# Last token group of a fused attention and feed-forward kernel: feed-forward units on the partitions, moments by products with ones

## The chip, the cores and the metric

The kernel runs on one core of one Trainium2 chip. The metric is the device time of one execution in microseconds, the median of several runs. Before the change it is 126.93 us (3 runs, 126.89 to 126.98).

## What is computed

Eight images and eight texts make 1536 tokens of 256 values. Images are cut into patches and multiplied by a weight, texts come as they are. Then comes a spiking attention block, which the change does not touch, and a feed-forward block, which it does. Cut to that block, the reference is:

```python
def _L0_ffn_ref(x, W_fc, ln_w, ln_b, W_proj):
    h = jnp.einsum('btd,hd->bth', x, absmean(W_fc))
    h = jax.nn.gelu(h, approximate=False)
    h = layernorm(h, ln_w, ln_b)
    return jnp.einsum('bth,dh->btd', h, absmean(W_proj))
...
h = h + _L0_ffn_ref(_layernorm(h, axis=-1), ...)
```

`absmean` makes the weights ternary (-1, 0, 1). The hidden width is 1024, and `layernorm` takes mean and variance of each token over its 1024 hidden units.

## The kernel before

The program writes out the instruction stream of each engine by hand: TensorE (PE), ScalarE (ACT), VectorE (DVE), GpSimd (POOL) and SyncE (SP, which issues all DMAs). Each stream runs in its written order, and semaphores order the streams against each other. The 1536 tokens are 12 tiles of 128 tokens in three groups of four tiles, worked on in the order 1, 2, 0 (`GROUP_ORDER`); s = 0, 1, 2 is the place in this order, so the "last group" (s = 2) holds the image tokens. fp32 accuracy in the products comes from splitting one operand into a high part (`_hi`, fp32r) and a low part (`_lo`), with two products each.

In the feed-forward block a tile goes through these steps.

- The second norm: DVE finds mean and variance; POOL subtracts the mean (`second_norm_scale`, L928) and takes the -1/2 power of the variance (`norm_rstd`, L931). PE transposes the tile (`transpose_x2`, L463), ACT copies the high part (L765) and DVE makes the low part (L1061).
- `up` (L585, L594): tokens are the stationary operand and the ternary up weight the moving one, so the result has tokens on the partitions and 1024 units in two PSUM banks. ACT's `gelu` (L808) takes both banks in one instruction and scales by `norm_rstd` of the token.
- Statistics: `g_statistics` (DVE, L1127, L1130) reads the 1024 hidden values of a token tile in two BN_STATS and one aggregate; after a group's last tile it makes `g_var` (L1135), POOL's `g_rsqrt` (L948) the reciprocal deviation `g_rstd`.
- `gT` (PE, L442): `gT_pair(s, i)` transposes two chunks of 128 hidden units of all four tiles, 8 transposes. ACT's `g_hi` (L814) multiplies by `ln_w` into the high part, DVE's `g_lo` (L1142) makes the low part.
- `down(s, i)` (PE, L436): 16 products for one tile, over 8 chunks and high and low part. It waits for all 8 low parts of its group.
- `finish` (DVE, L1150) multiplies the result by `g_rstd` and adds the residual; SP stores the tile. Before it, the mean has to be taken out: POOL's `subtract_mean` (L962 to L973) does this for s = 0 and 1, DVE's `subtract_last_mean` (L1157, L1162) for s = 2, both after `shift_h2` (POOL, L956).

The end of PE's order, in which the change lies, is:

```python
up_tile(2, 0)
for i in range(GROUP_TILES):
    gT_pair(1, i)
    if i + 1 < GROUP_TILES: up_tile(2, i + 1)
    down(0, i)
gT_pair(2, 0)
for i in range(GROUP_TILES):
    if i + 1 < GROUP_TILES: gT_pair(2, i + 1)
    down(1, i)
for i in range(GROUP_TILES): down(2, i)
```

DVE in the same stretch does `g_lo(1, i)`, one to two `g_statistics` (tiles 6 to 10, by `STATISTICS_AFTER`) and `finish(0, i)` for each i, then `g_lo(2, i)`, the statistics of tile 11 and `finish(1, i)`, then `subtract_last_mean` and four `finish(2, i)`. ACT alternates `g_hi(1, i)` with `gelu(2, i + 1)` and ends with `g_hi(2, i)`. PSUM banks are handed on by `bank_uses`; a product into a bank waits until its former content was read.

Of the kernel before, what the change touches and what calls it, by code (L numbers as in the profile page):

```python
# [22 lines left out]
P = 128  # L23
# [24 lines left out]
STATISTICS_AFTER = (((3,), (4,), (), (5,)), ((6, 7), (8,), (9,), (10,)), ((11,), (), (), ()))  # L48
# [6 lines left out]
def bank_uses():  # L55
# [96 lines left out]
    gT(image, 0)  # L152
    for i in range(GROUP_TILES):
        if i + 1 < GROUP_TILES:
            gT(image, i + 1, (0, 4, 0)[i])
        use(("down", GROUP_TILES * second + i), (6, 7, 2, 3)[i])
    for i in range(GROUP_TILES):
        use(("down", GROUP_TILES * image + i), (6, 7, 4, 5)[i])
# [3 lines left out]
def block(  # L162
# [6 lines left out]
    with ExitStack() as ctx:  # L169
# [41 lines left out]
        w_qkv_hi, _, _ = place("w_qkv_hi", [P, DIM_CHUNKS, 3 * DIM], fp32r)  # L211
        w_qkv_lo, _, _ = place("w_qkv_lo", [P, DIM_CHUNKS, 3 * DIM], fp32r)
        w_up, _, _ = place("w_up", [P, DIM_CHUNKS * HIDDEN])
# [4 lines left out]
        down_abs, _, _ = place("down_abs", [P, HIDDEN_CHUNKS * DIM], fp32, at_xn)  # L218
        squares, _, _ = place("squares", [P, P + HALF])
# [27 lines left out]
        g_var, _, _ = place("g_var", [P, TILES])  # L247
        g_rstd, _, _ = place("g_rstd", [P, TILES])
# [82 lines left out]
        g_var_ready, g_rstd_ready = sem("g_var_ready"), sem("g_rstd_ready")  # L331
        gT_hi_ready, gT_lo_ready = sem("gT_hi_ready"), sem("gT_lo_ready")
# [10 lines left out]
        def was_read(what):  # L343
# [19 lines left out]
            if kind == "rows":  # L363
                return rows_ready, 1
            if kind == "mix":
                return att_lo_ready, ATT_ORDER.index(tuple(at)) + 1
# [60 lines left out]
        def _(pe):  # L427
# [168 lines left out]

            def gT(s, c):
# [3 lines left out]
            def down_pairs(s, i, c):  # L601
                w = down_sign[:, DIM * c:DIM * (c + 1)]
                at = slice(P * i, P * (i + 1))
                return [(gT_hi[s % 2][:, c, at], w), (gT_lo[s % 2][:, c, at], w)]
# [123 lines left out]
            up_tile(2, 0)  # L728
            for i in range(GROUP_TILES):
                gT_pair(1, i)  # L730
                if i + 1 < GROUP_TILES:
                    up_tile(2, i + 1)
                down(0, i)
            gT_pair(2, 0)
            for i in range(GROUP_TILES):
                if i + 1 < GROUP_TILES:
                    gT_pair(2, i + 1)
                down(1, i)
            for i in range(GROUP_TILES):
                down(2, i)  # L740


        @blk.scalar
        def _(act):
# [53 lines left out]
            def gelu(s, i):  # L798
# [4 lines left out]
                if s >= 2:  # L803

                    act.wait_ge(gT_lo_ready, HIDDEN_CHUNKS * (s - 1))
                    act.wait_ge(g_moment, GROUP_TILES * (s - 2) + i + 1)
# [4 lines left out]

            def g_hi(s, i):
                for c in (2 * i, 2 * i + 1):
                    act.activation(gT_hi[s % 2][:, c, :], full(("gT", c, order[s])), ACT.Copy, scale=ln_w[:, c:c + 1])\  # L814
# [81 lines left out]
            gelu(2, 0)  # L896
            for i in range(GROUP_TILES):
                g_hi(1, i)
                if i + 1 < GROUP_TILES:
                    gelu(2, i + 1)  # L900
            for i in range(GROUP_TILES):
                g_hi(2, i)
# [3 lines left out]
        def _(pool):  # L906
# [11 lines left out]
            def second_norm_scale(pair):  # L918
# [7 lines left out]
                if pair > 1:  # L926
# [5 lines left out]
                    .then_inc(norm_rstd_ready, 1)  # L932

# [85 lines left out]
        def _(dve):  # L1019
# [117 lines left out]

            def g_lo(s, i):
                for c in (2 * i, 2 * i + 1):
                    dve.wait_ge(gT_hi_ready, HIDDEN_CHUNKS * s + c + 1)  # L1140
                    what = ("gT", c, order[s])
                    dve.scalar_tensor_tensor(gT_lo[s % 2][:, c, :], psum[:, BANK[what], :], ln_w[:, c:c + 1],  # L1142
                                             gT_hi[s % 2][:, c, :].bitcast(fp32), ALU.mult, ALU.subtract)\
# [134 lines left out]
            for s in range(GROUPS):  # L1278
                for i in range(GROUP_TILES):
                    g_lo(s, i)  # L1280
                    for n in STATISTICS_AFTER[s][i]:
                        g_statistics(n // GROUP_TILES, n % GROUP_TILES)
                    if s == 0 and i == 1:
                        x2_lo(4)
                        x2_lo(5)
                    if s == 1:
                        finish(0, i)
                    if s == 2 and i:
# [61 lines left out]
```

## Time and profile before

| | us |
|---|---|
| median of 3 runs | 126.93 |
| time of the profiled execution | 127.07 |
| its span in the profile | 125.3 |
| PE busy | 121.2 (97%) |
| DVE busy | 97.2 (78%) |
| ACT busy | 73.2 (58%) |
| POOL busy | 57.7 (46%) |

The span runs from the first to the last event that the profiler recorded; the execution's own time holds 1.8 us more around it. Busy shares are means over the whole span. Which engine sets the end of a stretch is read from the chain of work that ended last, which goes back from the last instruction to whatever released it.

### The profile page before, as it was taken

The numbers are of one execution on the slowest core, as the hardware profiler recorded it, in microseconds if no ns is written. First come the engines' busy times: TensorE is split into PE (matmuls) and PEld (weight loads), VectorE is DVE, ScalarE is ACT, GpSimd is POOL, SyncE is SP. The second block draws the span as 40 slices with busy tenths as digits, with TensorE's granted clock in tenths as the row PEclk, the third lists the DMA queues.
The fourth block names the chain that finished last, engine by engine and source line by source line (L and its number), as shares of the span: only waits on it lengthen the run. The fifth ranks groups of instructions, "written<-read, shape, count | busy, mean of one in ns | idle before, by whom it ended". The sixth has DMA issues, their size and how long they took to land.

```text
span 125.3 us, 2541 instructions
## 1 busy us (share of the span) xinstructions
PE 121.2 (97%) x966; PEld 106.0 (85%) x966; DVE 97.2 (78%) x237; ACT 73.2 (58%) x115; POOL 57.7 (46%) x81
## 2 busy tenths in 40 slices
PE   7998999999999999999999999999999999999991
PEld 7976887888888797889987778888899899999990
DVE  0028698998969985769899999998899959995621
ACT  4001949999999367798247568886944647440000
POOL 1004303012110537179859999598939896300000
PEclk9999999999999999999999999999999999999999
DMA  4999993012000030000000000000001111012212
GB/s 124 297 391 399 409 415 137 5 40 46 0 0 3 5 83 6 0 0 5 0 0 0 0 0 8 0 3 0 5 0 42 42 42 31 16 55 71 84 50 81
DMA packets 4620, 9.06 MB, mean 72 GB/s; under 512 B 640, under 2 KB 2688, under 8 KB 4352
## 3 DMA queue, kind: packets, MB, share of 16 engines
q1 hardware_dynamic: 4608, 8.90, 20.3%
q8 instruction: 8, 0.13, 0.5%
q14 instruction: 4, 0.03, 0.1%
HBM read 6.80 MB, written 1.57 MB: 67 GB/s over the span
## 4 chain that ended last, share of the span: by engine, by line
PE 88%; DMA 7%; SPq 2%; DVE 0%; issue 0%; DVEq 0%
PE psum L436 20%; PE psum L496 18%; PE psum L442 11%; PE psum L585 9%; PE psum L594 9%; DMA embed<-embed_in 7%; PE psum L624 3%; PE psum L564 3%; PE psum L538 3%; PE psum L569 3%; PE psum L451 2%; PE psum L565 2%; PE psum L463 2%; PE psum L514 2%; SPq L388 1%; PE psum L523 1%
## 5 line engine op out<-in xcount | busy, mean ns | idle before, releaser
L436 PE MATMUL psum<-down_sign,gT_hi 128*128 128x256 f32 x96 | 23.6, 286 | 0.0
L436 PE MATMUL psum<-down_sign,gT_lo 128*128 128x256 f32 x96 | 23.3, 283 | 0.0
L814 ACT ACTIVATE gT_hi<-psum,columns 128x512 fp32r<-128x512 f32 x24 | 15.1, 688 | 7.8 <-PE psum L442 7.8
L436 PEld LDWEIGHTS psum<-down_sign,gT_lo 128*128 128x128 f32 x96 | 18.4, 191 | 0.1
L436 PEld LDWEIGHTS psum<-down_sign,gT_hi 128*128 128x128 f32 x96 | 18.3, 191 | 0.1
L1142 DVE SCALAR_TENSOR_TENSOR gT_lo<-psum,columns,gT_hi 128x512 fp32r<-128x512 f32 x24 | 16.9, 744 | 1.6 <-ACT gT_hi L814 1.5
L808 ACT ACTIVATE g<-psum,norm_rstd 128x1024 f32<-128x1024 f32 x12 | 13.4, 1115 | 6.1 <-PE psum L594 5.7
L1127 DVE BATCH_NORM_STATS2 g_stats<-g 128x6 f32<-128x512 f32 x24 | 15.2, 674 | 0.0
L772 ACT ACTIVATE act_qkv<-psum,bn_shift,bn_slope 128x512 f32<-128x512 f32 x18 | 12.7, 777 | 3.1 <-DVE bn_shift L1102 3.1
L1028 DVE BATCH_NORM_STATS2 norm_stats<-h 128x6 f32<-128x256 f32 x20 | 7.3, 413 | 9.0 <-DMA h<-text_in 8.9
L585 PE MATMUL psum<-up_sign,x2T_hi 128*128 128x512 f32 x48 | 13.9, 411 | 0.0
L1068 DVE BATCH_NORM_STATS2 bn_stats<-psum 128x6 f32<-128x512 f32 x18 | 12.1, 691 | 1.9 <-PE psum L496 1.9
L594 PE MATMUL psum<-up_sign,x2T_low 128*128 128x512 f32 x48 | 13.2, 396 | 0.0
L496 PE MATMUL psum<-xnT_hi,w_qkv_hi 128*128 128x512 f32 x32 | 13.1, 410 | 0.0
L442 PE MATMUL psum<-squares,g 128*128 128x128 f32 x96 | 12.6, 274 | 0.0
L496 PE MATMUL psum<-xnT_lo,w_qkv_hi 128*128 128x512 f32 x32 | 12.5, 392 | 0.0
L496 PE MATMUL psum<-xnT_hi,w_qkv_lo 128*128 128x512 f32 x32 | 12.5, 390 | 0.0
L936 POOL TENSOR_TENSOR bn_rstd<-bn_var,minus_half 128x1 f32<-128x1 f32 x6 | 4.0, 674 | 17.0 <-DVE bn_var L1078 17.0
L624 PE MATMUL psum<-embed 128*128 128x256 f32 x48 | 11.3, 385 | 0.5 <-DMA embed<-embed_in 0.5
L442 PEld LDWEIGHTS psum<-squares,g 128*128 128x128 f32 x96 | 10.7, 140 | 0.8 <-DVE x2T_low L1061 0.3
L624 PEld LDWEIGHTS psum<-embed 128*128 128x128 f32 x48 | 8.7, 190 | 2.4 <-DMA embed<-embed_in 1.3
L594 PEld LDWEIGHTS psum<-up_sign,x2T_low 128*128 128x128 f32 x48 | 8.9, 188 | 2.2 <-DVE x2T_low L1061 0.3
(110 smaller groups left out, 246.3 us busy)
## 6 DMA issues: line engine op xcount, KB each, us to landing
embed<-embed_in SPq DMA_DIRECT2D x6, 384.0 KB, 6.3
out<-h SPq DMA_DIRECT2D x12, 128.0 KB, 1.7
h<-text_in SPq DMA_DIRECT2D x2, 512.0 KB, 7.1
w_up<-w_up_in SPq DMA_DIRECT2D x1, 1024.0 KB, 9.6
w_down<-w_down_in SPq DMA_DIRECT2D x1, 1024.0 KB, 11.6
w_qkv<-w_qkv_in SPq DMA_DIRECT2D x1, 512.0 KB, 8.4
w_qkv<-w_qkv_in SPq DMA_DIRECT2D x1, 256.0 KB, 7.7
w_proj<-w_proj_in SPq DMA_DIRECT2D x1, 256.0 KB, 11.7
```

The costliest lines, as they stand in the source:

```text
L436: last = pe.matmul(dst, stationary, moving, start=(i == 0), stop=(i == len(pairs) - 1))
L442: last = pe.transpose(bank[:, P * i:P * (i + 1)], source, identity)
L496: last = pe.matmul(bank, stationary, moving, start=(i == 0), stop=(i == len(pairs) - 1))
L585: pe.matmul(bank, x2T_hi[:, k, at], w, start=(k == 0), stop=False)
L594: last = pe.matmul(bank, x2T_low[:, k, at], w, start=False, stop=(k == DIM_CHUNKS - 1))
L624: last = pe.matmul(psum[:, BANK[("embed", t)], 0:DIM], embed[:, f, P * t:P * (t + 1)], embed[:, f, GROUP:GROUP + DIM], start=(f == 0), sto ...
L772: act.activation(act_qkv[:, j, cols(group)], psum[:, BANK[what], :], ACT.Sigmoid, bias=bn_shift[:, j:j + 1], scale=bn_slope[:, j:j + 1])\
L808: act.activation(g[:, GROUP_TILES * (s % 2) + i, :], psum[:, bank:bank + 2, :], ACT.Gelu, scale=norm_rstd[:, 1, t:t + 1])\
L814: act.activation(gT_hi[s % 2][:, c, :], full(("gT", c, order[s])), ACT.Copy, scale=ln_w[:, c:c + 1])\
L1068: dve.bn_stats(bn_stats[:, j, 6 * group:6 * (group + 1)], full(("qkv", m, c, group)))\
L1127: dve.bn_stats(g_stats[:, t, half, :], g[:, GROUP_TILES * (s % 2) + i, 512 * half:512 * (half + 1)])\
L1142: dve.scalar_tensor_tensor(gT_lo[s % 2][:, c, :], psum[:, BANK[what], :], ln_w[:, c:c + 1], gT_hi[s % 2][:, c, :].bitcast(fp32), ALU.mult, ...
```

## The change

For the last group only, the up product is turned around: a chunk of 128 rows of the ternary weight is stationary, the 512 tokens of the group are the moving operand (`up_by_hidden`), so hidden units come out on the partitions, as `down` needs them. The eight `gT` transposes per pair of the last group (32 in all) are gone, and ACT and DVE make high and low parts from `g` in SBUF (`hi_by_hidden`, `lo_by_hidden`) and no longer from PSUM. Since a token's units now lie across partitions, `g_statistics` of the last group is replaced: ACT squares `g`, DVE adds the four blocks of `g` and of its squares (three additions of 1024 columns each, and one of 512 each), PE multiplies both sums by a column of ones (`sums_by_token`, behind the first `down(2, 0)`) and DVE makes mean and variance from that (`moments_of_sums`). `norm_rstd` of the last group is multiplied into its tokens by POOL ahead of the transposes, and no longer by `gelu`. The statistics of tiles 6 and 7 stay behind `g_lo(1, 0)`. The low parts of the last group share memory with those of the first.

```diff
-STATISTICS_AFTER = (((3,), (4,), (), (5,)), ((6, 7), (8,), (9,), (10,)), ((11,), (), (), ()))
+STATISTICS_AFTER = ((3,), (4,), (), (5,))
+CHUNKS_APART = HIDDEN // (2 * P)
+SUMS_BEHIND = 0
...
+            def up_by_hidden(j):
+                what = ("up", GROUP_TILES * order[2] + j)
+                claim(what)
+                claim(("up2", what[1]))
+                pe.wait_ge(xT_hi_ready, DIM_CHUNKS * GROUPS + PAIRS)
+                for i in range(2):
+                    for k in range(DIM_CHUNKS):
+                        w = up_sign[:, HIDDEN * k + P * (2 * j + i):HIDDEN * k + P * (2 * j + i + 1)]
+                        pe.matmul(psum[:, BANK[what] + i, :], w, x2T_hi[:, k, cols(order[2])], start=(k == 0), stop=False)
...
+            def sums_by_token():
+                bank = claim(("sums",))
+                pe.wait_ge(g_sum_ready, CHUNKS_APART)
+                pe.wait_ge(square_sum_ready, CHUNKS_APART)
+                for q, total in enumerate((g_sum, square_sum)):
+                    for i in range(GROUP_TILES):
+                        last = pe.matmul(bank[:, GROUP_TILES * q + i:GROUP_TILES * q + i + 1], total[:, P * i:P * (i + 1)],
+                                         ones[:, 0:1], start=True, stop=True)
...
             for i in range(GROUP_TILES):
                 gT_pair(1, i)
                 if i + 1 < GROUP_TILES:
-                    up_tile(2, i + 1)
+                    up_by_hidden(i + 1)
                 down(0, i)
-            gT_pair(2, 0)
             for i in range(GROUP_TILES):
-                if i + 1 < GROUP_TILES:
-                    gT_pair(2, i + 1)
                 down(1, i)
             for i in range(GROUP_TILES):
                 down(2, i)
+                if i == SUMS_BEHIND:
+                    sums_by_token()
...
+            gelu_by_hidden(0)
+            g_hi(1, 0)
+            gelu_by_hidden(1)
+            g_hi(1, 1)
+            gelu_by_hidden(2)
+            square_by_hidden(0)
+            g_hi(1, 2)
+            square_by_hidden(1)
+            gelu_by_hidden(3)
+            g_hi(1, 3)
+            square_by_hidden(2)
+            for c in range(HIDDEN_CHUNKS // 2):
+                hi_by_hidden(c)
+            square_by_hidden(3)
+            for c in range(HIDDEN_CHUNKS // 2, HIDDEN_CHUNKS):
+                hi_by_hidden(c)
...
                 pool.tensor_tensor(norm_rstd[:, 1, ts], norm_var[:, 1, ts], minus_half[:, 0:2], ALU.pow)\
                     .then_inc(norm_rstd_ready, 1)
+                if pair > 3:
+                    pool.wait_ge(norm_rstd_ready, GROUPS + pair + 1)
+                    for t in range(first_tile(pair), first_tile(pair) + 2):
+                        pool.tensor_scalar(xn[:, t, :], h[:, t, :], norm_moments[:, 1, t, 0:1],
+                                           norm_rstd[:, 1, t:t + 1], ALU.subtract, ALU.mult).then_inc(xn2_ready[pair], 1)
...
+            def add_to_sum(j):
+                dve.wait_ge(g_ready, 2 * GROUP_TILES + j + 1)
+                if j > 1:
+                    dve.wait_ge(g_sum_ready, j - 1)
+                dve.tensor_tensor(g_sum[:, :], g[:, 0, :] if j == 1 else g_sum[:, :], g[:, j, :], ALU.add)\
+                    .then_inc(g_sum_ready, 1)
...
+            def lo_by_hidden(c):
+                dve.wait_ge(gT_hi_ready, 2 * HIDDEN_CHUNKS + c + 1)
+                dve.scalar_tensor_tensor(gT_lo[2][:, c, :], g[:, c // 2, GROUP * (c % 2):GROUP * (c % 2 + 1)], ln_w[:, c:c + 1],
+                                         gT_hi[2][:, c, :].bitcast(fp32), ALU.mult, ALU.subtract)\
+                    .then_inc(gT_lo_ready, 1)
...
+            g_lo(1, 0)
+            g_statistics(1, 2)
+            g_statistics(1, 3)
+            finish(0, 0)
+            g_lo(1, 1)
+            finish(0, 1)
+            add_to_sum(1)
+            g_lo(1, 2)
+            add_to_sum(2)
+            finish(0, 2)
+            add_to_square_sum(1)
+            g_lo(1, 3)
+            finish(0, 3)
+            add_to_sum(3)
+            for c in range(2):
+                lo_by_hidden(c)
+            add_to_square_sum(2)
+            for c in range(2, 4):
+                lo_by_hidden(c)
+            finish(1, 0)
+            add_halves(g_sum, g_sum_ready)
+            lo_by_hidden(4)
+            add_to_square_sum(3)
+            lo_by_hidden(5)
+            finish(1, 1)
+            lo_by_hidden(6)
+            lo_by_hidden(7)
+            add_halves(square_sum, square_sum_ready)
+            finish(1, 2)
+            finish(1, 3)
+            sums = full(("sums",))
+            moments_of_sums(sums[:, 0:GROUP_TILES], sums[:, GROUP_TILES:2 * GROUP_TILES], GROUP_TILES * image, GROUP_TILES, 0)
             subtract_last_mean()
```

## Rows read from the trace of the kernel before

**Rows 1.** The page, busy us, share of the span and instructions per engine

```profile
PE 121.2 (97%) x966; PEld 106.0 (85%) x966; DVE 97.2 (78%) x237; ACT 73.2 (58%) x115; POOL 57.7 (46%) x81
```

**Rows 2.** Chain that ended last, its end: start us, us, what

```profile
94.43 1.91 PE psum L436 x16
...
101.84 1.91 PE psum L436 x16
103.75 1.75 PE psum L442 x16
...
111.06 11.52 PE psum L436 x96
...
122.67 0.48 DVE h L1150
```

**Rows 3.** Timeline of DVE in the last stretch: start us, us, line, operation

```profile
94.24 1.40 DVE L1142 SCALAR_TENSOR_TENSOR gT_lo<-psum,columns,gT_hi 128x512 fp32r<-128x512 f32 x2
...
101.08 0.48 DVE L1150 SCALAR_TENSOR_TENSOR h<-psum,g_rstd,h 128x256 f32<-128x256 f32 x1 [0.69 <-PE psum L436]
...
111.66 1.40 DVE L1142 SCALAR_TENSOR_TENSOR gT_lo<-psum,columns,gT_hi 128x512 fp32r<-128x512 f32 x2
...
115.58 1.68 DVE L1162 SCALAR_TENSOR_TENSOR h<-rows,g_mean_slope,h 128x256 f32<-128x256 f32 x4
```

**Rows 4.** DVE operations like the new ones: groups by line and form

```profile
L1142 DVE SCALAR_TENSOR_TENSOR gT_lo<-psum,columns,gT_hi 128x512 fp32r<-128x512 f32 x24 | 16.9, 744 | 1.6 <-ACT gT_hi L814 1.5
```

**Rows 5.** DVE operations with both tensors in SBUF: timeline of DVE

```profile
39.95 1.28 DVE L1090 SCALAR_TENSOR_TENSOR down_sign<-down_abs,thresholds,down_sign 128x1024 fp32r<-128x1024 f32 x1
...
52.95 1.28 DVE L1232 SCALAR_TENSOR_TENSOR act_qkv<-act_qkv 128x512 f32<-128x512 f32 x2
```

**Rows 6.** ACT in the last stretch: timeline, idle time and releaser in brackets

```profile
99.14 1.11 ACT L808 ACTIVATE g<-psum,norm_rstd 128x1024 f32<-128x1024 f32 x1 [1.06 <-PE psum L594]
101.44 1.27 ACT L814 ACTIVATE gT_hi<-psum,columns 128x512 fp32r<-128x512 f32 x2 [1.19 <-PE psum L442]
```

**Rows 7.** A transpose that waited for DVE: DVE's timeline

```profile
80.43 1.40 DVE L1142 SCALAR_TENSOR_TENSOR gT_lo<-psum,columns,gT_hi 128x512 fp32r<-128x512 f32 x2
```

**Rows 8.** The chain around the same wait, and the transposes ahead of it

```profile
80.56 0.88 PE psum L463 x8
...
81.89 0.65 PE psum L442 x4
```

**Rows 9.** The chain, one product of a 128x128 fp32 operand with few columns

```profile
32.33 0.12 PE psum L655 x2
```

**Rows 10.** POOL's small operation on bn_rstd: duration ns min, median, max

```profile
L936 POOL TENSOR_TENSOR bn_rstd<-bn_var,minus_half x6: 538/550/936, 26.9 to 50.8; 128x1 f32<-128x1 f32 x6
```

**Rows 11.** DVE beside POOL, DVE first: DVE's and POOL's timelines

```profile
43.42 0.68 DVE L1225 TENSOR_TENSOR w_proj_lo<-w_proj,w_proj_hi 128x512 fp32r<-128x512 f32 x1
...
43.58 0.93 POOL L936 TENSOR_TENSOR bn_rstd<-bn_var,minus_half 128x1 f32<-128x1 f32 x1 [0.84 <-DVE bn_var L1078]
```

**Rows 12.** DVE beside POOL, POOL first: POOL's and DVE's timelines

```profile
59.98 0.82 POOL L931 TENSOR_TENSOR norm_rstd<-norm_var,minus_half 128x2 f32<-128x2 f32 x1 [0.43 <-DVE norm_var L1036]
...
60.15 0.60 DVE L1256 TENSOR_SCALAR xn<-h,norm_moments 128x256 f32<-128x256 f32 x2
```

**Rows 13.** POOL's timeline, second norm of the last pair and the last stretch

```profile
75.70 0.72 POOL L931 TENSOR_TENSOR norm_rstd<-norm_var,minus_half 128x2 f32<-128x2 f32 x1
...
97.25 0.93 POOL L970 TENSOR_SCALAR row_term<-rows,g_mean_slope 128x256 f32<-128x256 f32 x1
98.26 0.75 POOL L973 TENSOR_TENSOR h<-h,row_term 128x256 f32<-128x256 f32 x1
...
102.65 2.81 POOL L956 TENSOR_TENSOR h<-h,rows 128x256 f32<-128x256 f32 x4
...
108.40 1.04 POOL L948 TENSOR_TENSOR g_rstd<-g_var,minus_half 128x4 f32<-128x4 f32 x1 [2.94 <-DVE g_var L1135]
```

**Rows 14.** PE's first products after the start: PE's timeline

```profile
0.87 3.21 PE L617 MATMUL psum<-minus_half 128*128 128x128 f32 x14 [0.87 <-POOL minus_half L907]
```

More of the change, by code:

```diff
@@ L218, in block @@
         down_abs, _, _ = place("down_abs", [P, HIDDEN_CHUNKS * DIM], fp32, at_xn)
+        part, _, _ = place("gT_hi2", [P, HIDDEN_CHUNKS, GROUP], fp32r, at_w_up)
+        gT_hi.append(part)
+        gT_lo.append(gT_lo[0])
+        g_square, _, after = place("g_square", [P, 2, 2 * GROUP], fp32, at_w_qkv)
+        square_sum, _, after = place("square_sum", [P, 2 * GROUP], fp32, after)
+        assert after <= at_w_up
+        after = at_xn + 2 * HIDDEN_CHUNKS * GROUP * floats
+        g_sum, _, after = place("g_sum", [P, 2 * GROUP], fp32, after)
+        assert after <= at_xnT_lo + DIM_CHUNKS * TOKENS * floats
         squares, _, _ = place("squares", [P, P + HALF])
@@ L364, in was_read @@
                 return rows_ready, 1
+            if kind == "sums":
+                return g_var_ready, 3
             if kind == "mix":
@@ L595, in up @@
                     last.then_inc(bank_full[BANK[("up", t)] + half], 1)
+            def up_by_hidden(j):
[7 more added lines that the diff above has]
+                        pe.matmul(psum[:, BANK[what] + i, :], w, x2T_hi[:, k, cols(order[2])], start=(k == 0), stop=False)
+                pe.wait_ge(xT_lo_ready, DIM_CHUNKS * GROUPS + PAIRS)
+                for i in range(2):
+                    for k in range(DIM_CHUNKS):
+                        w = up_sign[:, HIDDEN * k + P * (2 * j + i):HIDDEN * k + P * (2 * j + i + 1)]
+                        last = pe.matmul(psum[:, BANK[what] + i, :], w, x2T_low[:, k, cols(order[2])], start=False,
+                                         stop=(k == DIM_CHUNKS - 1))
+                    last.then_inc(bank_full[BANK[what] + i], 1)
+            def sums_by_token():
[6 more added lines that the diff above has]
+                                         ones[:, 0:1], start=True, stop=True)
+                last.then_inc(bank_full[BANK[("sums",)]], 1)
             def gT(s, c):
@@ L1276, in _ @@
             x2_lo(3)
[L1278 to L1288, printed above, removed]
-                        finish(1, i - 1)
-            finish(1, GROUP_TILES - 1)
+            for i in range(GROUP_TILES):
+                g_lo(0, i)
+                for n in STATISTICS_AFTER[i]:
+                    g_statistics(n // GROUP_TILES, n % GROUP_TILES)
+                if i == 1:
+                    x2_lo(4)
+                    x2_lo(5)
+            g_lo(1, 0)
[30 more added lines that the diff above has]
+            moments_of_sums(sums[:, 0:GROUP_TILES], sums[:, GROUP_TILES:2 * GROUP_TILES], GROUP_TILES * image, GROUP_TILES, 0)
             subtract_last_mean()
```

73 lines of the change are left out of this document (52 added, 21 removed).

## The prediction, made before the result was known

> **What bounds the kernel now.** I read the busy times first: PE works 97% of the span, no other engine above 78% [rows 1]. Then the end of the chain of waits: from 94.43 to 122.58 us it is PE alone, without a gap, and only the last `finish` stands behind it [rows 2]. So the kernel is bound by PE, and less work on PE would be a gain, but only until another engine is late. The third view, DVE's timeline, says how soon that is. DVE ends the last low part, which all four `down(2, i)` wait for, at 111.66 + 1.40 = 113.06 us [rows 3]. PE gets to `down(2, 0)` in the middle of its last 11.52 us: six `down` stand in it, 1.92 each, two of them for s = 1, so at 114.90 [rows 2]. DVE is ahead of PE by 1.84 us, which is less than what the change takes from PE.
>
> **What PE loses and gains.** Out go 32 transposes: 16 took 1.75 us [rows 2], so 3.50 us, all on the chain. The turned up product has as many products of the same shape (8 of 128x128 by 512 columns a tile), so I price it at nothing. In come the sums: 8 products with an fp32 operand of 128x128 and one column. One such product with two columns took 0.12 us [rows 9], so 0.96; I take 1.0. The bounds are 0.9 and, at a transpose's 0.109 for each of the 16 instructions that 8 fp32 products make, 1.75. Alone this gives 2.5 us less.
>
> **Does PE still find its low parts ready?** That is DVE's sum, and I lay it out in time. Prices by start to start, in a run where each overlaps its successor by 0.08 us:
> - low part of 512 columns: 0.66 (two in 1.40, one 0.744) [rows 3, 4]. It takes a pointer scalar. The new one reads both tensors from SBUF, still with the pointer. Two operations on 512 columns, both in SBUF and without pointer, took 1.28, so 0.60 each [rows 5]. I take 0.66; bounds 0.60 and 0.70.
> - addition of 1024 columns: the operation of 1024 with pointer took 1.28, so 1.20 in a run [rows 5]; less 0.06 for the pointer, 1.14. Bounds 1.08 and 1.20. Addition of 512: 0.60.
> - `finish`: 0.40 (0.48 less the overlap) [rows 3].
>
> Up to `g_lo(1, 1)` DVE's work is the same as before; that ends at 94.24 + 2 x 0.66 = 95.56 [rows 3]. PE's too, up to `down(0, 3)` at 103.75 [rows 2].
> `finish(0, 1)` must wait for `down(0, 1)`, which ends at 94.43 + 1.91 = 96.34 [rows 2], and starts 0.09 later, the distance of the last `finish` from PE's end at 122.58: 96.43 to 96.83. Addition 1 to 97.97, `g_lo(1, 2)` to 99.29, addition 2 to 100.43. `finish(0, 2)` comes at 101.08, as before [rows 3], to 101.48; squares 1 to 102.62; `g_lo(1, 3)` to 103.94, its last result at 103.28 + 0.74 = 104.02. Then `finish(0, 3)` 104.34, addition 3 105.48, low parts 0 and 1 106.80, squares 2 107.94, low parts 2 and 3 109.26, `finish(1, 0)` 109.66, halves 110.26, low part 4 110.92, squares 3 112.06, low part 5 112.72, `finish(1, 1)` 113.12, low part 6 113.78, low part 7 with its result at 113.78 + 0.74 = **114.52**.
> DVE is thus 1.46 us later than before, because six additions of 1024 and one of 512 weigh more than the statistics of four tiles did, and PE wants the result earlier.
>
> PE restarts late: a transpose that waited for a low part ended at 80.43 + 1.40 = 81.83 began at 81.89, and its four took 0.65 where four take 0.44 [rows 2, 7, 8]. So 0.06 + 0.21 = 0.27 is lost at each wait. `down(1, 0)` waits for `g_lo(1, 3)`: 104.02 + 0.27 + 1.91 = 106.20, the three after it to 111.93. `down(2, 0)` starts at 114.52 + 0.27 = 114.79, after **2.9 us** in which PE does nothing, and ends at 116.70. Sums to 117.70, three `down` to 123.43, last `finish` at 123.52 where it was at 122.67 [rows 2]. **The sum is +0.85 us**: 3.5 taken away, 1.0 added, 0.54 and 2.86 lost in two waits, 0.05 of roundings.
>
> **Is that last `finish` ready?** It is behind moments, power, `g_mean_slope` and `subtract_last_mean`. From 117.70: five small DVE operations on 4 columns, an estimated 0.2 each, half of a `finish` of 256; POOL's power 1.04 [rows 13] and 0.1 to hand over; four shifts 1.68 [rows 3]; three `finish` 1.2. That makes 122.7, some 0.8 before it is wanted. The moments hang on PE, so they cost nothing as long as the sums are behind `down(2, 0)`. The first three stores now come 0.40 apart and end their issue before the fourth.
>
> **ACT.** Squares (1024 columns, as long as a `gelu`, 1.11) and high parts from SBUF (0.63 at most, half of 1.27) [rows 6]: square 0 and 1 fall into the waits of over 1 us ahead of `g_hi` and `gelu` that ACT has [rows 6]; square 2 follows `g_hi(1, 3)`, 102.71 to 103.8, high part 0 at 104.4, 1 at 105.1, before DVE wants them at 105.48. The last high part is there by 110. Nothing, unless ACT is a microsecond slower than this.
>
> **POOL's second norm.** For pairs 4 and 5 the power (0.72) goes ahead of the scaled subtraction; the last such result moves from 75.70 to 76.4 [rows 13], and PE transposes at 80.56 [rows 8]. Covered by 4 us.
>
> **The shared path of DVE and POOL.** The added DVE operations read two tensors from SBUF. Where DVE did that with POOL behind it, POOL suffered: its power on one column took 0.93 instead of 0.55, ending when the DVE operation was over, and DVE's operation took its usual 0.68 [rows 10, 11]. POOL has at 97.25 some 8 us of work left, up to 102.65 + 2.81 = 105.46 [rows 13], and it is not wanted before 118, so delays of POOL are free; its results for `finish(1, 0)` to `(1, 3)` are wanted from 109 on. What DVE does when POOL was first is shown once: POOL's power began at 59.98, DVE's subtraction at 60.15, and two of these took 0.60, with POOL's 0.82 stretched from 0.72 [rows 12, 13]. DVE did not wait. So I price it at nothing, but that POOL operation read two columns only; the upper bound is the second rival.
> The Trainium skill, page "SBUF — State Buffer", section "Who interferes with whom", has it that a VectorE instruction with two SBUF inputs contends with a GpSimd instruction that reads SBUF, and that whoever issues first blocks the other fully. With the trace this agrees where DVE was first (0.93 for 0.55) and not at 60.15 us; by the page the sum would be that of the second rival.
>
> **The rivals.**
> 1. *DVE is late (forecast).* +0.85 on the median of 126.93 is 127.78; the profiled execution, at 127.07, stands 0.14 above that median, and I count from the median. Low parts at 0.60 and additions at 1.08 (four of them count, those behind 101.48) take 0.72 off, sums at 1.75 and the dear prices add 1.3: 127.0 to 129.1.
> 2. *DVE waits for POOL.* Addition 1, addition 2, squares 1 and addition 3 each meet a POOL operation of 0.75 to 0.93 under way [rows 13]. If DVE waits only when it enters a run of such operations, the waits left after its idle time are 0.65 up to addition 3 and 0.34 twice behind `finish(1, 0)` and `(1, 1)`: +1.3, 129.1. If every meeting lets a POOL operation through, ten of them, +4.2: 132.0. For it: rows 11 show that the path is shared. Against: rows 12.
> 3. *The additions run at double rate.* The subtraction of 256 columns at 60.15 took 0.26 from start to start where `finish` of the same width takes 0.40 [rows 3, 12]; so DVE can read SBUF faster. At 0.60 instead of 1.14 the four additions behind 101.48 save 2.16 us, with the first wait of PE gone and the second down to some 0.5: about 125.4, faster than before. It decides from an addition of about 0.9 downwards. Against: 0.60 for 512 columns with two SBUF operands [rows 5] is no double rate.
> 4. *TensorE's clock falls in the gap.* The first 14 products, 128 columns, took 3.21 us, 0.229 each, against 0.109 for a transpose of as many columns: 1.2 instead of 2.4 GHz, after an idle engine [rows 2, 14]. This lower stretch lasted 3 us; as much of it behind the 2.9 us gap costs 1.5 us: 129.3, up to 7.6 more if all four `down(2, i)` run so. Against: no gap of that length is in this trace, so nothing bears on it.
>
> **Chances.** Forecast 0.52 (of which 0.08 ends within 0.2% of before and 0.03 below); second rival 0.25; third 0.10; fourth 0.10; that something here hides another 0.6 us, and the time stays, 0.03. A measurement of this kernel can tell about 0.2% (0.25 us) from no change. So faster 0.13, same 0.11, slower 0.76. The range from 126.9 to 130.5 leaves out the third rival (0.10), the dear end of the second and fourth (0.09).
>
> **What the next profile would show.** Right: additions near 1.2 us each, the last `gT_lo` ending near 114.5, PE idle for 2 to 3 us ahead of `down(2, 0)` with DVE's `gT_lo` as releaser, the sums in about 1 us, PE's end near 123.4. Wrong: additions of 0.6, or a `gT_lo` ending before 113.5 (then faster); additions of 2 us, or starting only where a POOL operation ends (second rival); `down(2, i)` of over 3 us each (fourth).

## The result and the profile after

The kernel became slower: 137.21 us median of five runs (132.70, 132.96, 137.21, 137.41, 137.62) where before has 126.93. The profiled execution is the one of 132.70 us, with a span of 130.9 (before 125.3). A ratio, here 1.0467 (95% 1.0430 to 1.0504) and so below, leaves out runs that are over 1.5% longer than their kernel's fastest; the three left out here had a mean granted clock of 0.95, against 0.974 and 0.986, and no trace of them exists. Everything below on the kernel after is of the run of 132.70.

The page of the kernel after, its busy times, which answer to [rows 1], and the granted clock in 40 slices of the span:

```profile
span 130.9 us, 2519 instructions
...
PE 121.8 (93%) x950; PEld 106.6 (81%) x950; DVE 102.6 (78%) x236; ACT 76.7 (59%) x119; POOL 64.8 (49%) x81
...
PEclk9999999999999999999999999999999999855999
```

PE is down from 97% to 93%, and its clock, full all through before, falls near the end. The end of the chain that ended last, as in [rows 2] (start us, us, what; L452 is `down`, L638 the sums):

```profile
115.35 1.33 DVE gT_lo L1250 x2
116.68 0.14 issue
116.81 3.75 PE psum L452 x16
120.57 1.79 PE psum L638 x16
122.35 5.86 PE psum L452 x48
...
128.31 0.48 DVE h L1266
```

The path that was PE alone now goes through DVE's last low part. PE waited 5.1 us for it, its longest wait in this stretch; `down(2, 0)` then took 3.75 us instead of 1.91, the sums 1.79, and the last three `down` their usual time. DVE's timeline in the same stretch, which answers to [rows 3] (L1232 and L1240 are additions, L1250 the new low parts, L1245 additions of halves):

```profile
104.00 1.22 DVE L1232 TENSOR_TENSOR g_sum<-g_sum,g 128x1024 f32<-128x1024 f32 x1
105.13 2.38 DVE L1250 SCALAR_TENSOR_TENSOR gT_lo<-g,columns,gT_hi 128x512 fp32r<-128x512 f32 x2
107.44 1.76 DVE L1240 TENSOR_TENSOR square_sum<-square_sum,g_square 128x1024 f32<-128x1024 f32 x1
109.12 2.37 DVE L1250 SCALAR_TENSOR_TENSOR gT_lo<-g,columns,gT_hi 128x512 fp32r<-128x512 f32 x2
111.41 0.48 DVE L1266 SCALAR_TENSOR_TENSOR h<-psum,g_rstd,h 128x256 f32<-128x256 f32 x1
...
113.07 1.22 DVE L1240 TENSOR_TENSOR square_sum<-square_sum,g_square 128x1024 f32<-128x1024 f32 x1
...
115.26 1.41 DVE L1250 SCALAR_TENSOR_TENSOR gT_lo<-g,columns,gT_hi 128x512 fp32r<-128x512 f32 x2
```

The same addition takes 1.76 us at 107.44 and 1.22 at 113.07; two low parts take 2.37 and 2.38 around it and 1.41 at the end. What differs is POOL, which is busy until 110.94. POOL's timeline, for [rows 13]:

```profile
96.85 1.77 POOL L1046 TENSOR_SCALAR row_term<-rows,g_mean_slope 128x256 f32<-128x256 f32 x1
...
101.40 1.57 POOL L1049 TENSOR_TENSOR h<-h,row_term 128x256 f32<-128x256 f32 x1
...
103.07 0.92 POOL L1046 TENSOR_SCALAR row_term<-rows,g_mean_slope 128x256 f32<-128x256 f32 x1
104.07 1.74 POOL L1049 TENSOR_TENSOR h<-h,row_term 128x256 f32<-128x256 f32 x1
105.78 5.16 POOL L1032 TENSOR_TENSOR h<-h,rows 128x256 f32<-128x256 f32 x4
```

The four shifts took 5.16 us where they took 2.81 before, and an L1049 1.74 instead of 0.75. So both engines are stretched in the same microseconds. It began earlier: two of POOL's operations took 1.77 and 1.57 beside the first additions, where 0.93 and 0.74 were their times before. So the shifts, at 102.65 to 105.46 before, came to stand at 105.78 to 110.94, beside the low parts. PE and its clock in windows of 2 us (start:end us, length, busy us of PE, PEld, DVE, ACT, POOL with counts, granted clock, DMA share, GB/s):

```profile
112.00:114.00 2.00, 0.00 (x0) 0.00 (x0) 2.00 (x3) 0.00 (x0) 0.00 (x0) 0.96 0.20 66
...
118.00:120.00 2.00, 2.00 (x12) 2.00 (x11) 0.05 (x1) 0.00 (x0) 0.00 (x0) 0.50 0.39 131
120.00:122.00 2.00, 2.00 (x18) 2.00 (x17) 0.00 (x0) 0.00 (x0) 0.00 (x0) 0.83 0.00 0
122.00:124.00 2.00, 2.00 (x19) 2.00 (x19) 0.53 (x4) 0.00 (x0) 0.97 (x1) 1.00 0.00 0
```

The clock goes to 0.50 (1.2 of 2.4 GHz) while PE waits, near 114, and comes back near 120.7; `down(2, 0)` falls into that stretch whole.

**Where the time went.** The two profiles don't run level ahead of the changed stretch; `finish(0, 0)` stands at 93.84 before and 93.44 after, so 0.40 is added to the times of after to compare them. The prediction's timeline of DVE then holds to 0.2 us up to the first new low part, where 105.48 was said and 105.53 found. From there:

| step, from start to start | predicted | measured | more |
|---|---|---|---|
| low parts 0 and 1 | 1.32 | 2.31 | 0.99 |
| squares 2 | 1.14 | 1.68 | 0.54 |
| low parts 2 and 3 | 1.32 | 2.29 | 0.97 |
| all else to the end of the last low part, 117.07 (114.52 said) | 5.26 | 5.26 | 0.00 |

That makes the last low part 2.55 us later than forecast. Behind it `down(2, 0)` ends a further 1.72 late, the sums 0.79 and the last three `down` 0.13. Together 5.19 us on the forecast +0.85, less the 0.40 by which after is ahead at `finish(0, 0)`: +5.64, and the last `finish` stands at 128.31 where it stood at 122.67.

### The profile page after: what moved, and what is told of

Its sections match the earlier page's. It is cut to its first block, busy times and chain, and to the rows that moved or that the text cites. A ratio compares the mean times of both kernels' runs of the same rounds, so it can differ in the third digit from the quotient of the medians.

```text
span 130.9 us, 2519 instructions
## 1 busy us (share of the span) xinstructions
PE 121.8 (93%) x950; PEld 106.6 (81%) x950; DVE 102.6 (78%) x236; ACT 76.7 (59%) x119; POOL 64.8 (49%) x81
## 3 DMA queue, kind: packets, MB, share of 16 engines
HBM read 6.80 MB, written 1.57 MB: 64 GB/s over the span
## 4 chain that ended last, share of the span: by engine, by line
PE 85%; DVE 11%; issue 2%; POOL 0%; DVEq 0%; POOLq 0%
PE psum L512 17%; PE psum L452 13%; PE psum L669 8%; PE psum L458 7%; PE psum L601 6%; PE psum L610 6%; DVE gT_lo L1250 4%; DVE square_sum L1240 3%; PE psum L622 3%; PE psum L627 3%; PE psum L662 3%; PE psum L580 2%; PE psum L554 2%; PE psum L585 2%; PE psum L467 2%; PE psum L581 2%
## 5 line engine op out<-in xcount | busy, mean ns | idle before, releaser
L452 PE MATMUL psum<-down_sign,gT_hi 128*128 128x256 f32 x96 | 25.0, 297 | 5.5 <-DVE gT_lo L1250 5.1
L452 PE MATMUL psum<-down_sign,gT_lo 128*128 128x256 f32 x96 | 24.6, 294 | 0.0
L452 PEld LDWEIGHTS psum<-down_sign,gT_hi 128*128 128x128 f32 x96 | 19.4, 202 | 6.0 <-issue 5.8
L452 PEld LDWEIGHTS psum<-down_sign,gT_lo 128*128 128x128 f32 x96 | 19.5, 203 | 0.1
L1258 DVE SCALAR_TENSOR_TENSOR gT_lo<-psum,columns,gT_hi 128x512 fp32r<-128x512 f32 x16 | 11.2, 742 | 0.8 <-ACT gT_hi L876 0.8
L876 ACT ACTIVATE gT_hi<-psum,columns 128x512 fp32r<-128x512 f32 x16 | 10.1, 690 | 2.9 <-PE psum L458 2.9
L1032 POOL TENSOR_TENSOR h<-h,rows 128x256 f32<-128x256 f32 x12 | 10.8, 930 | 0.0
L848 ACT ACTIVATE g<-psum,norm_rstd 128x1024 f32<-128x1024 f32 x8 | 8.9, 1115 | 3.1 <-PE psum L610 2.3
L1019 POOL TENSOR_TENSOR h<-h,proj_bias 128x256 f32<-128x256 f32 x12 | 8.5, 739 | 4.2 <-DVE down_sign L1166 4.2
L1024 POOL TENSOR_TENSOR g_rstd<-g_var,minus_half 128x4 f32<-128x4 f32 x3 | 3.1, 1034 | 14.2 <-DVE g_var L1224 12.1
L1203 DVE BATCH_NORM_STATS2 g_stats<-g 128x6 f32<-128x512 f32 x16 | 10.1, 671 | 0.0
L1046 POOL TENSOR_SCALAR row_term<-rows,g_mean_slope 128x256 f32<-128x256 f32 x8 | 9.1, 1138 | 0.8
L601 PE MATMUL psum<-up_sign,x2T_hi 128*128 128x512 f32 x32 | 9.2, 410 | 0.0
```

The source lines that it names most:

```text
L452: last = pe.matmul(dst, stationary, moving, start=(i == 0), stop=(i == len(pairs) - 1))
L601: pe.matmul(bank, x2T_hi[:, k, at], w, start=(k == 0), stop=False)
L876: act.activation(gT_hi[s][:, c, :], full(("gT", c, order[s])), ACT.Copy, scale=ln_w[:, c:c + 1])\
L1032: pool.tensor_tensor(h[:, t, :], h[:, t, :], rows[:, 1, :], ALU.add).then_inc(h2_shifted, 1)
L1046: pool.tensor_scalar(row_term[:, :], rows[:, 0, :], g_mean_slope[:, t:t + 1], None, ALU.mult)\
L1203: dve.bn_stats(g_stats[:, t, half, :], g[:, GROUP_TILES * (s % 2) + i, 512 * half:512 * (half + 1)])\
```

## Experiments

The theory after the result had three parts: DVE's operations with two SBUF operands and POOL's operations that read SBUF take turns (2.5 us); the wait of PE that grows from it brings the lower clock (1.7 us); the sums cost 0.11 an instruction (0.8 us). The rival for the first was that the new operations are dear by themselves, for the second that `down(2, 0)` is slow for its operands. Where a run is said to be aligned, it is by `finish(0, 1)`, which follows PE's `down(0, 1)` (96.13 in the kernel after, 96.43 in the forecast); with the shifts earlier `finish(0, 0)` itself comes 0.2 late, as `g_var` ahead of it runs beside a shift and takes 0.36 instead of 0.16.

**POOL's shifts earlier.** POOL's order has the shift of the last group ahead of the second group's mean, so that POOL is done sooner.

```diff
             subtract_mean(0)
+            shift_h2(2)
             g_rsqrt(1)
             subtract_mean(1)
-            shift_h2(2)
```

> Edit: POOL's shift of the last group's residual (four additions, which in the changed kernel run beside the low parts of the last group) goes ahead of the reciprocal deviation of the second group. Theory (DVE operations with two SBUF tensors and POOL operations that read SBUF take turns on one path): the four DVE operations that took about 0.5 us too long between 105 and 111 us mostly take their usual 0.74 and 1.22, at most two such waits remain, the last gT_lo ends 1 to 2 us earlier, PE's wait falls from 5.1 to 3 to 4 us, time 130 to 131.5. Rival (these DVE operations are simply dear because both tensors lie in SBUF): all durations as before, time 132.7 to 133.

Measured: ratio 1.0290 (1.0214 to 1.0366); four runs of 129.82, 131.06, 131.45 and 134.32 us, with a mean clock of 0.999, 0.985, 0.987 and 0.961. The profiled run is the longest. DVE's timeline of it:

```profile
105.82 1.89 DVE L1250 SCALAR_TENSOR_TENSOR gT_lo<-g,columns,gT_hi 128x512 fp32r<-128x512 f32 x2
107.64 1.21 DVE L1240 TENSOR_TENSOR square_sum<-square_sum,g_square 128x1024 f32<-128x1024 f32 x1
108.77 1.40 DVE L1250 SCALAR_TENSOR_TENSOR gT_lo<-g,columns,gT_hi 128x512 fp32r<-128x512 f32 x2
```

POOL's last operation, 1.73 us from 104.77, touches only the first low part, and that alone is still 0.49 long; the addition is back at 1.21 and the second pair at 1.40. The last low part ends 1.9 us earlier than in the kernel after (aligned). The operations are not dear by themselves; POOL is what makes them so. The wait of PE is 3.1 us, and in this run the clock still fell, 0.6 us after PE had started again. The end of this run's chain:

```profile
115.49 3.22 PE psum L452 x16
118.71 3.20 PE psum L638 x16
121.92 7.89 PE psum L452 x48
```

The windows show 0.50 from 116 to 126 us, so here the sums and half of the three `down` are slow too. Against their times at full clock in the next run (1.68 and 5.87), and `down` at 1.91, that is 1.3, 1.5 and 2.0 us: 4.8 lost, more than what the earlier low part gave. The run of 129.82, at a clock of 0.999, did not lose it.

**Products in the wait.** PE gets 20 products that nobody uses in front of `down(2, 0)`, so that it doesn't stand still.

```diff
                 down(1, i)
+            pe.wait_ge(g_ready, 2 * GROUP_TILES + 3)
+            for n in range(20):
+                pe.matmul(psum[:, 1, :], up_sign[:, 0:P], x2T_hi[:, 0, cols(order[2])], start=True, stop=True)
             for i in range(GROUP_TILES):
                 down(2, i)
```

> Edit: 20 products of 512 columns into a free PSUM bank (nobody reads them) between down(1, 3) and down(2, 0), some 4.6 us of PE work in a wait of 5.1 us. Theory (the clock falls to half because PE stands idle): granted clock 1.00 throughout, down(2, 0) in 1.9 instead of 3.75 us, time about 131.0, and all runs together, none near 137. Rival (down(2, 0) is slow for another reason, its operands or bank): down(2, 0) stays at 3.7 us, time 132.7 or more.

Measured: 131.46 us median, ratio 1.0346 (1.0304 to 1.0387); mean clock 1.00. DVE's rows are as in the kernel after (2.38, 1.76, 2.37). The chain:

```profile
117.25 2.15 PE psum L452 x16
119.40 1.68 PE psum L638 x16
121.08 5.87 PE psum L452 x48
```

`down(2, 0)` takes 2.15 us again with the same operands, so its 3.75 was the clock, and work that is thrown away saves 1.2 us over the profiled run of the kernel after (1.7 aligned) and some 6 against its longer runs. The sums stay at 1.68 at full clock: 0.105 an instruction. That is their price, not the clock's.

**Additions cut to 8 columns.** This run leaves out nearly all of the additions behind the first, and so the statistics.

```diff
-                dve.tensor_tensor(g_sum[:, :], g[:, 0, :] if j == 1 else g_sum[:, :], g[:, j, :], ALU.add)\
+                w = slice(0, 2 * GROUP if j == 1 else 8)
+                dve.tensor_tensor(g_sum[:, w], g[:, 0, :] if j == 1 else g_sum[:, w], g[:, j, w], ALU.add)\
...
-                dve.tensor_tensor(square_sum[:, :], square_sum[:, :], g_square[:, (j - 1) % 2, :], ALU.add)\
+                dve.tensor_tensor(square_sum[:, 0:8], square_sum[:, 0:8], g_square[:, (j - 1) % 2, 0:8], ALU.add)\
```

> Edit: of the additions for the sums, all but the first take 8 columns instead of 1024 or 512, which leaves the moments of the last group incomplete; number and order of the operations stay. Theory (DVE's additions make PE wait, the rest of the change is a gain): last gT_lo at about 110 us, no wait of PE ahead of down(2, 0) and no lower clock, 3.5 us of transposes gone against 1.8 us of sums: time 125.0 to 125.7. Rival (something on PE itself, such as the turned up product or the sums, costs the time): 127 or more although DVE is early.

Measured: 126.81 us median, ratio 0.9977 (0.9954 to 0.9999); the expectation missed by over a microsecond. DVE's timeline:

```profile
104.87 2.46 DVE L1251 SCALAR_TENSOR_TENSOR gT_lo<-g,columns,gT_hi 128x512 fp32r<-128x512 f32 x2
...
110.92 1.40 DVE L1251 SCALAR_TENSOR_TENSOR gT_lo<-g,columns,gT_hi 128x512 fp32r<-128x512 f32 x2
```

One pair still meets POOL (2.46), and eight low parts and two `finish` are enough to end at 112.32; PE still waits 0.8 us. So where the statistics cost DVE almost nothing and one turn is left, the change is worth 0.3 us: of 3.5 us of transposes the sums take 1.68, this wait 0.8, and about 0.7 is left, by subtraction, for PE's slow starts.

**Low parts first.** From the first experiment on: all eight low parts behind `finish(0, 3)`, the additions after them, the sums behind `down(2, 1)`, ACT's high parts ahead of its last two squares. DVE's new order:

```diff
             finish(0, 2)
-            add_to_square_sum(1)
             g_lo(1, 3)
             finish(0, 3)
-            add_to_sum(3)
-            for c in range(2):
-                lo_by_hidden(c)
-            add_to_square_sum(2)
-            for c in range(2, 4):
+            for c in range(8):
                 lo_by_hidden(c)
             finish(1, 0)
+            add_to_square_sum(1)
+            add_to_sum(3)
             add_halves(g_sum, g_sum_ready)
```

> Edit: as the first run, and DVE makes all eight low parts straight behind finish(0, 3), the remaining additions after that; ACT makes the high parts ahead of the last two squares; the sums stand behind down(2, 1). Theory: low parts are ready by about 110, before PE wants them at 111.4; sums are ready at about 114.7; granted clock 1.00, PE's end about 121, and the moments' chain of 3.6 us behind the sums sets the end or nearly: time 125.8 to 126.7, faster than the kernel before by 0.3 to 1.0. Rival (DVE's whole load is too much in any order): PE waits for the sums or the last finish for the moments, 127.5 or more.

Measured: 128.40 us median, ratio 1.0107 (1.0060 to 1.0153): by the ratios 2.3 us better than the first experiment, but a miss: 125.8 to 126.7 was expected. PE no longer waited for low parts but 1.44 us, ahead of `down(2, 1)`, for `finish(1, 1)`, which was queued behind the additions and frees its bank. The sums then moved the moments to 118.93 and the last four `finish` to 122.42, behind PE.

So the same with `finish(1, 1)` right behind the low parts and the first addition of squares back in its place (and the addition of squares 2 ahead of the halves):

```diff
             finish(0, 2)
+            add_to_square_sum(1)
             g_lo(1, 3)
...
             finish(1, 0)
-            add_to_square_sum(1)
+            finish(1, 1)
             add_to_sum(3)
```

> Edit: as the run with the low parts first, but the first addition of squares goes back ahead of g_lo(1, 3), where DVE was idle, and finish(1, 1) goes straight behind the low parts, since PE waited 1.4 us for it ahead of down(2, 1). Theory (the moments' chain and these two waits are what is left): sums ready at about 115.2 instead of 116.8, PE without a wait over 0.5 us, finish(2, 0) at about 121.0 instead of 122.4, last finish at about 122.2: time 126.3 to 126.9, equal to or up to 0.6 faster than the kernel before. Rival (DVE's load is too much in any order): 127.5 or more.

Measured: 127.42 us median of 12 runs beside 127.11 before, ratio 1.0022 (1.0005 to 1.0038); some 0.5 over what was expected. DVE's timeline:

```profile
104.48 5.86 DVE L1248 SCALAR_TENSOR_TENSOR gT_lo<-g,columns,gT_hi 128x512 fp32r<-128x512 f32 x8
...
117.95 0.16 DVE L1215 TENSOR_SCALAR g_moments<-psum 128x4 f32<-128x4 f32 x1 [1.32 <-PE psum L638]
...
121.45 1.65 DVE L1264 SCALAR_TENSOR_TENSOR h<-psum,g_rstd,h 128x256 f32<-128x256 f32 x4
```

No wait of PE is over 0.5 us now, and the end is another: from the sums' end the moments, POOL's power and the shifts take 3.5 us, and four `finish` in a row follow. The end is now DVE's, behind the sums, and no longer PE's.

**POOL that reads, POOL that writes.** To price the turns by themselves, POOL gets work behind its shifts, in the kernel with products in the wait: six additions of 256 columns whose result nobody uses, or 24 fills of 256 columns.

```diff
             shift_h2(2)
+            pool.wait_ge(h2_complete, 8)
+            for n in range(6):
+                pool.wait_ge(row_term_ready, 8 + n)
+                pool.tensor_tensor(row_term[:, :], rows[:, 0, :], rows[:, 1, :], ALU.add).then_inc(row_term_ready, 1)
```

> Edit: on top of the run with filler products, POOL makes six more additions that read SBUF (their result is used by nobody) behind its last shift, beside DVE's operations from 111 to 117 us. Theory (POOL operations that read SBUF and DVE operations with two SBUF tensors take turns): DVE's operations of 0.74 and 1.22 in that stretch are stretched by about 0.5 each, five or six times, the last gT_lo ends 2.5 to 3 us later. Rival (only the shift of POOL, or nothing, disturbs DVE): DVE's rows unchanged, last gT_lo as in the filler run.

```diff
             shift_h2(2)
+            pool.wait_ge(h2_complete, 8)
+            for n in range(24):
+                pool.wait_ge(row_term_ready, 8 + n)
+                pool.memset(row_term[:, :], 0.0).then_inc(row_term_ready, 1)
```

> Edit: as the run with six more additions on POOL, but with 24 fills of the same tile, which read nothing. Theory (it is the reading that takes turns): DVE's operations keep 0.74 and 1.22 us and the last gT_lo ends as in the filler run, within 0.2 us. Rival (any POOL operation, or its writing, holds DVE up): DVE's operations stretched as beside the additions.

Measured, one run each: 133.41 and 130.95 us. DVE's timeline with the reads:

```profile
112.03 0.83 DVE L1252 TENSOR_TENSOR g_sum<-g_sum 128x512 f32<-128x512 f32 x1
112.78 1.23 DVE L1257 SCALAR_TENSOR_TENSOR gT_lo<-g,columns,gT_hi 128x512 fp32r<-128x512 f32 x1
113.93 1.76 DVE L1247 TENSOR_TENSOR square_sum<-square_sum,g_square 128x1024 f32<-128x1024 f32 x1
```

and the same stretch with the fills:

```profile
111.78 0.68 DVE L1252 TENSOR_TENSOR g_sum<-g_sum 128x512 f32<-128x512 f32 x1
112.38 0.74 DVE L1257 SCALAR_TENSOR_TENSOR gT_lo<-g,columns,gT_hi 128x512 fp32r<-128x512 f32 x1
113.04 1.22 DVE L1247 TENSOR_TENSOR square_sum<-square_sum,g_square 128x1024 f32<-128x1024 f32 x1
```

Beside reads each low part and the addition are again 0.5 longer (1.23 for 0.74, 1.76 for 1.22), the last two low parts together 0.54 and the halves 0.15: 2.2 us, a little under what was expected. Beside fills nothing is. It is the reads that meet, not POOL being busy. The Trainium skill, page "SBUF — State Buffer", section "Who interferes with whom", states this: a VectorE instruction with two SBUF inputs contends with a GpSimd instruction that reads SBUF, and not with one that only writes. Both runs agree with it.

**Squares in 16 bits.** In the last order but with sums behind `down(2, 0)`: squares and their sums held as 16-bit floats, so the variance comes from squares rounded to that, and the four products that sum the squares take 16-bit operands too.

```diff
-SUMS_BEHIND = 1
+SUMS_BEHIND = 0
...
-        g_square, _, after = place("g_square", [P, 2, 2 * GROUP], fp32, at_w_qkv)
-        square_sum, _, after = place("square_sum", [P, 2 * GROUP], fp32, after)
+        g_square, _, after = place("g_square", [P, 2, 2 * GROUP], mybir.dt.float16, at_w_qkv)
+        square_sum, _, after = place("square_sum", [P, 2 * GROUP], mybir.dt.float16, after)
```

> Edit: as the run before it in this list, with the squares and their sums kept as 16-bit floats, so the moments of the last group are coarser, and the sums again behind down(2, 0). Theory (DVE's additions are the price that makes the change a loss): the additions of squares take 0.6 instead of 1.2 us, sums are ready at about 113.8 when PE gets there, PE has no wait over 0.5 us, last finish at about 120.9: time 125.0 to 125.8, faster than the kernel before by 1.2 to 2. Rival (16-bit additions of two SBUF tensors are no faster): as the run before it or slower, 126.5 or more.

Measured: 125.63 to 127.90 us over seven runs, 125.6 to 125.8 where the mean clock was 1.00 and 127.1 to 127.9 where it was 0.986; the ratio is 0.9880 (0.9841 to 0.9918), but the median of all seven, 127.10, is that of before, 127.11. The profiled run is one at 0.986. PE's timeline where the sums begin, and then the windows:

```profile
114.11 0.69 PE L639 MATMUL psum<-ones,g_sum 128*128 128x1 f32 x5 [0.82 <-DVE square_sum L1245]
```

```profile
114.00:116.00 2.00, 1.89 (x17) 1.93 (x18) 1.27 (x6) 0.00 (x0) 0.10 (x1) 0.84 0.33 112
116.00:118.00 2.00, 2.00 (x12) 2.00 (x11) 0.99 (x4) 0.00 (x0) 0.94 (x1) 0.50 0.06 19
```

PE waited only 0.82 us for the sums' operand, did products of one column, and behind them, from 115.4 to 118.8 us, the clock is at 0.50. In the run with the additions cut a wait of 0.80 us, with `down(2, 0)` behind it, left the clock up. So the same with the sums behind `down(2, 1)`, where they need not wait:

```diff
-SUMS_BEHIND = 0
+SUMS_BEHIND = 1
```

> Edit: as the run with 16-bit squares, with the sums behind down(2, 1) instead of down(2, 0), so that PE does not wait for them. Theory (the lower clock came from the 0.8 us wait together with the one-column products right behind it): PE has no wait ahead of the sums, granted clock 1.00 in all of them, sums end near 116.3, last finish near 121.1: time 125.5 to 126.1, all runs within 0.5 us of each other. Rival (the one-column products alone lower the clock): runs spread over 2 us again, granted clock 0.50 in some stretch behind the sums.

Measured: 125.78 us median beside 126.97 before, ratio 0.9901 (0.9881 to 0.9922), all seven runs at a mean clock of 0.994 or more. DVE's timeline:

```profile
104.96 5.75 DVE L1250 SCALAR_TENSOR_TENSOR gT_lo<-g,columns,gT_hi 128x512 fp32r<-128x512 f32 x8
...
113.76 0.68 DVE L1240 TENSOR_TENSOR square_sum<-square_sum,g_square 128x1024 f16<-128x1024 f16 x1
```

The addition in 16 bits takes 0.68 us instead of 1.21, and that is not all. Beside the last order in fp32, of 127.42 us, the moments come 1.49 us earlier (aligned): 0.63 because PE gets to the sums earlier, 0.52 of it by an earlier `down(1, 0)`, and 0.87 because the sums take 0.91 instead of 1.78. The squares' part of them holds PE for 0.10 us, four instructions from 116.82 on with the next product at 116.92, where in fp32 it was eight and 0.90. With that the idea of the change beats both kernels, by 1% against before, with coarser moments.

**The forecast's own conditions.** Shifts earlier and 13 products in the wait, together: what is left should be the forecast with dearer sums.

> Edit: the changed kernel with both the early shift on POOL and 13 filler products ahead of down(2, 0) (some 2.8 us in a wait that is then about 3.3 us). Theory (turns on the shared path and the lower clock are all that the forecast left out, but for the price of the sums, 1.7 instead of 1.0 us): the forecast of 127.8 plus 0.7: 128.3 to 129.2, runs together within 0.5 us. Rival (a further cost is still unnamed): 129.5 or more.

Measured: 129.66 us median of four runs (129.18 to 130.15), ratio 1.0213 (1.0178 to 1.0247), clock 1.00; half a microsecond over the expectation's upper end and so a case for its rival, a further cost. The profiled run took 130.06. DVE's timeline and the chain:

```profile
106.20 1.90 DVE L1253 SCALAR_TENSOR_TENSOR gT_lo<-g,columns,gT_hi 128x512 fp32r<-128x512 f32 x2
...
114.33 1.40 DVE L1253 SCALAR_TENSOR_TENSOR gT_lo<-g,columns,gT_hi 128x512 fp32r<-128x512 f32 x2
```

```profile
115.88 2.14 PE psum L452 x16
118.02 1.68 PE psum L638 x16
119.70 5.87 PE psum L452 x48
...
125.66 0.48 DVE h L1269
```

Aligned (0.70 off) the last low part ends at 115.03 where 114.52 was said, with one turn of POOL left in it (1.90 for 1.40), and the last `finish` stands at 124.96 where 123.52 was said: 0.51 from that turn, 0.68 from the sums, and 0.25 from slower starts and `down` of 1.96. The 0.70 itself lies ahead of the changed stretch, 0.54 of it already at 32 us, where the first product behind that of `abs_sums` starts at 32.85 instead of 32.31. So under the forecast's own conditions its terms hold in this trace, but for the sums, the turn that is left and the 0.25.

## Why the prediction missed

It said slower (0.76) and was right in that, and wrong in the size: 127.8 with a range to 130.5, where 132.7 and 137 came. By its steps:

- *PE bounds, and DVE is late next.* Held. PE's wait ahead of `down(2, 0)` has DVE's `gT_lo` as releaser, as forecast, at 5.1 us instead of 2.9.
- *Transposes away, turned up product free.* Held: a tile's up product takes twice 0.92 us on the chain, as before, and `finish(0, 3)` came within 0.07 us of the forecast time.
- *Prices of DVE's operations.* Held wherever POOL was idle: 1.13 from start to start for an addition (1.14 said), 0.66 for a low part, 0.60 for a half. The third rival, additions at double rate, is out for fp32.
- *The shared path priced at nothing.* **This step failed.** The upper bound was worked out as the second rival, and each of the five operations between 105.13 and 111.41 paid 0.5 us. The row on which I set it aside [rows 12] was no test of it. Its POOL operation had two columns to read, and its DVE operation, the subtraction `xn<-h,norm_moments`, reads one tensor and a scalar for each partition, not two tensors; that of the row that spoke for it [rows 11] reads two, as the new ones do. (POOL's power there ended 0.4 us behind DVE's operation, at 44.51, and not with it.) The trace of before could have settled it: POOL's timeline has operations of 256 columns from 95.41 on, and DVE's `g_statistics`, which read one tensor, took 1.28 us beside them and 1.28 with POOL idle (rows below), while POOL's kept 0.93 and 0.73. In the kernel after the additions in that place read two, and POOL was held up at once. So the rule of the Trainium skill that stood beside the row was borne out by the runs above, and no row was against it. A second premise of the step failed with it, that "delays of POOL are free": held up by the additions, POOL's shifts moved beside the low parts, which PE waits for. The additions that the second rival named paid 0.08, 0.23 and twice nothing; the low parts and squares 2 behind them paid the 2.5 us by which the sum missed here. The second rival's lower case, a wait only on entering a run of operations, was wrong as well, since each of the run paid; its dear case, ten meetings, was twice what came.
- *The sums at 1.0 us.* Mis-sized: 1.68 at full clock, by the upper bound of 1.75. The price was taken from a single product that the chain showed with 0.12 [rows 9]; in a run of them each of the 16 instructions takes 0.105, so eight products cost nearly what 16 transposes do.
- *The clock as a rival of its own, 0.10.* The mechanism was right and came in the run: 1.7 us for the profiled one, near the 1.5 said. That is in part luck: the low stretch was put at 3 us and lasted 6.8, of which 3.0 fell into the wait itself. And the rows from which it was put there [rows 14] do not show it in the granted clock, which the profile has at 1.00 from the start. The mistake was to hold it apart from the others. The gap feeds it: POOL's turns lengthened the wait from 2.9 to 5.1 us, and after the 3.1 us left without most of them the clock still fell in the profiled run (first experiment; in one run of four it did not). The cases add up, and a range from taking one at a time was too narrow: 127.8 + 0.8 + 2.5 + 1.7 is 132.8.
- *The last `finish` is ready, ACT and POOL's norm cost nothing.* Held. The moments' chain, 3.8 us said to the first `finish`, took 3.5, and only where the low parts were mended did it set the end (127.42).

The rows of before on `g_statistics`, with POOL at work at 95.56 and idle at 106.60:

```profile
95.56 1.28 DVE L1127 BATCH_NORM_STATS2 g_stats<-g 128x6 f32<-128x512 f32 x2
...
106.60 1.28 DVE L1127 BATCH_NORM_STATS2 g_stats<-g 128x6 f32<-128x512 f32 x2
```

Open: why the low stretch of the clock lasts 3.4 us in one run, 7 in another and 10 in a third. The kernel after has runs at 137 whose mean clock, 0.95 over a span of 135.4 us, comes to an estimated 13.5 us at 0.50. Had PE been at work in all of that, it would have lost 6.8 us, 4.8 more than in the profiled run, and the runs are 4.5 to 4.9 longer; without a trace that is argued and not shown. Open too is why only four of seven runs with the 16-bit squares and early sums lost the clock.

## What to carry to other kernels

Before pricing a contention at nothing, lay the other engine's queue beside the new operations and check that the row that speaks for nothing has as many tensors to read on both engines as they will have; a turn here costs DVE 0.5 us an operation. That an engine has slack doesn't make its delays free: ask what its late work will stand beside. A new wait on PE is to be priced with the lower clock behind it, and rivals that lengthen one another belong into one case and one range. Where a late engine makes something that PE waits for beside something that PE wants later, the former goes first; but what is put off needs its own path to the end laid out too.

## What was not expected of the hardware

- DVE with two SBUF operands and POOL reading SBUF take turns operation by operation: five DVE operations 0.5 us longer each, four POOL shifts 5.16 instead of 2.81 us. 24 fills by POOL cost DVE nothing, and neither did POOL's reads cost DVE's operations with one SBUF tensor (two BN_STATS 1.28 us with and without).
- The clock fell to 0.50 after PE waits of 5.1 and 3.1 us (of the latter not in every run), and in four of seven runs with one of 0.82 us followed by one-column products; after waits of 0.80 and 1.44 us with `down` behind them it stayed up. Discarded products in waits of 5.1 and some 3 us kept it at 1.00.
- Eight products of fp32 128x128 with one column cost 1.68 us; four of 16-bit operands 0.10, where four in fp32 cost some 0.85.
- An addition of 1024 columns from SBUF takes 1.21 us in fp32 and 0.68 in 16 bits.
